# A vision tower on one core: new instruction order in the first attention, and edits to the second attention's set-up, residual and weight loads

### What does this kernel compute?

```
h = patch_tokens(x)                                  # 128 images, 169 tokens, 128 features
h = h + lsh_attention(layernorm(h))                  # "first attention", stage lsh
h = h + ffn(layernorm(h))                            # "second attention" (att) and experts (moe)

def lsh_attention(x):                                # 8 heads of 16
    q, v = x @ Wq + bq, x @ Wv + bv
    bucket = bits of ([q, 1] @ hyperplanes >= 0)     # 5 bits per head and token
    scores = q @ q.T / sqrt(128)
    same = bucket_i == bucket_j
    return softmax(scores * (30 + same)) @ v

def ffn(x):
    o = softmax(q @ k.T / 4) @ v @ Wo + bo
    t = layernorm(x + o) * g + b
    expert = argmax(softmax(t @ gate_W + gate_b))    # one of 8
    return gate * (gelu(t @ W1[expert] + b1) @ W2[expert] + b2)
```

### What was edited?

In the first attention the order of the pieces changes on all five engines: projections, means, numerators, exponentials and centring move to other places of the step, some run one or two pairs further ahead (so `cent` has three buffers instead of two, and the lead is 6 steps instead of 4), and the epsilon is added where ScalarE copies the variance row, which takes one VectorE operation out of `guess`. In the second attention the set-up's loads are split over two queues and its clearing over VectorE (ahead of the wait for the loads) and GpSimd; the residual is turned straight from `hT` instead of from a copy made by DMA, the two 41-column parts first and then the two 128-column parts; and the experts' weights are loaded at step 42 instead of step 64.

```diff
--- before.py
+++ after.py
-        cent = [n.sb(f"cent{p}", [128, N2]) for p in range(2)]
+        cent = [n.sb(f"cent{p}", [128, N2]) for p in range(3)]
-        LEAD, LAG, LOOP0 = 4, 3, 6
+        LEAD, LAG, LOOP0 = 6, 3, 6
                 def step(s):
                     i = s.i
-                    if s.has(3):
...
-                        sp.dma_start(std_dram[p, 0:N2].rearrange("(r c) -> r c", c=VC), rstd[:]).then_inc(sem("std_st"), 16)
-                    if s.has(-2):
-                        p = s.mod(-2, 2)
...
                     if s.has(0):
                         keys_max(s, 0, 1)
-                    if s.has(3):
...
                         sp.dma_start(den[:], den_dram[p].rearrange("(r c) -> r c", c=26)).then_inc(sem("den"), 16)
+                    if s.has(1):
+                        store_max(s, 0)
                     if s.has(4):
-                        sp.wait_ge(sem("vrow"), i + 5)
+                        p = s.mod(4, 2)
+                        sp.wait_ge(sem("rs"), (i + 5) * NEWTON_OPS)
...
+                        sp.dma_start(std_dram[p, 0:N2].rearrange("(r c) -> r c", c=VC), rstd[:]).then_inc(sem("std_st"), 16)
+                    if s.has(5):
+                        sp.wait_ge(sem("vrow"), i + 6)
...
                         sp.dma_start(vc[:], vrow[:]).then_inc(sem("vc"), 16)
-                    if s.has(1):
-                        keys_max(s, 1, 0)
                     if s.has(-1):
                         p = s.mod(-1, 2)
...
                         sp.dma_start(rec_dram[p].rearrange("(r c) -> r c", c=26), rec[:]).then_inc(sem("rec_st"), 16)
+                    if s.has(1):
+                        keys_max(s, 1, 0)
+                    if s.has(4):
+                        p = s.mod(4, 2)
...
+                        sp.dma_start(rsb[p][:], std_dram[p, 0:N2].rearrange("(o c) -> o c", o=1).broadcast_to(
+                            [128, N2])).then_inc(sem(f"rsb{p}"), 16)
+                    if s.has(-1):
+                        p = s.mod(-1, 2)
+                        sp.wait_ge(sem("rec_st"), 16 * i)
...
+                            sp.dma_start(rbc[p][64 * g:64 * g + 64, :], rec_dram[p].rearrange(
...
                     if s.has(1):
                         store_max(s, 1)
                 steps(sp, LEAD, LAG, LOOP0, step)
...
                 def project(s):
-                    p, x = s.i + 2, xh[s.mod(2, 3)][:, :, 0:T]
+                    p, x = s.i + 3, xh[s.mod(3, 3)][:, :, 0:T]
...
                 def mean(s):
-                    after(pe, sem("vrow"), s.i + 4)
-                    until(pe, sem("ve"), s.i + 1, PAIRS)
-                    mm(g2[:, 0:N2], mean_w[:], h_of(s.i + 4), start=True, stop=True).then_inc(sem("mean"), 1)
+                    after(pe, sem("vrow"), s.i + 6)
+                    until(pe, sem("ve"), s.i + 2, PAIRS)
+                    mm(g2[:, 0:N2], mean_w[:], h_of(s.i + 6), start=True, stop=True).then_inc(sem("mean"), 1)
...
                 def step(s):
-                    if s.has(2):
-                        project(s)
-                    if s.has(4):
-                        mean(s)
                     if s.has(1):
                         scores(s, 0)
                     if s.has(-1):
                         weighted(s, -1, 1)
+                    if s.has(1):
+                        values(s)
                     if s.has(2):
                         planes(s)
                     if s.has(1):
-                        values(s)
                         buckets(s, 1, 1)
-                    if s.has(4):
+                    if s.has(5):
                         variance(s)
                     if s.has(1):
                         maxima(s, 0)
+                    if s.has(-2):
+                        numerators(s)
+                    if s.has(1):
                         scores(s, 1)
                     if s.has(0):
                         weighted(s, 0, 0)
-                    if s.has(-2):
-                        numerators(s)
+                    if s.has(6):
+                        mean(s)
                     if s.has(2):
                         buckets(s, 2, 0)
+                    if s.has(3):
+                        project(s)
                     if s.has(1):
                         maxima(s, 1)
                 steps(pe, LEAD, LAG, LOOP0, step)
...
                 def step(s):
-                    if s.has(-1):
-                        exponentials(s, -1, 1, 1)
-                    if s.has(2):
-                        with_bias(s)
-                    if s.has(4):
+                    if s.has(5):
                         square(s)
                     if s.has(0):
                         exponentials(s, 0, 0, 0)
@@ -791,16 +789,21 @@
                         outputs(s, -1, 1)
                     if s.has(1):
                         v_copy(s)
-                        same(s, 1, 1)
                     if s.has(0):
                         exponentials(s, 0, 0, 1)
-                    if s.has(4):
+                    if s.has(1):
+                        same(s, 1, 1)
+                    if s.has(5):
                         v_row(s)
                     if s.has(0):
+                        exponentials(s, 0, 1, 0)
                         outputs(s, 0, 0)
-                        exponentials(s, 0, 1, 0)
                     if s.has(2):
                         same(s, 2, 0)
+                    if s.has(0):
+                        exponentials(s, 0, 1, 1)
+                    if s.has(3):
+                        with_bias(s)
                 steps(act, LEAD, LAG, LOOP0, step)
 
...
                 def center(s):
-                    dve.wait_ge(sem("mean"), s.i + 5)
-                    after(dve, sem("sq"), s.i + 3)
-                    after(dve, sem("xh"), s.i + 3)
-                    nc.vector.tensor_tensor(cent[s.mod(4, 2)][:], h_of(s.i + 4), g2[:, 0:N2],
+                    dve.wait_ge(sem("mean"), s.i + 7)
+                    after(dve, sem("sq"), s.i + 4)
+                    after(dve, sem("xh"), s.i + 4)
+                    nc.vector.tensor_tensor(cent[s.mod(6, 3)][:], h_of(s.i + 6), g2[:, 0:N2],
                                             ALU.subtract).then_inc(sem("cent"), 1)
...
-                    nth = s.i + 4
...
-                    nc.vector.tensor_scalar(var[:], vc[:], EPS_LN, None, ALU.add).then_inc(sem("vread"), 1)
-                    dve.wait_ge(sem("vread"), nth + 1)
-                    nc.vector.tensor_scalar(nbits[:], var[:].bitcast(I32), 1, None,
+                    nc.vector.tensor_scalar(nbits[:], vc[:].bitcast(I32), 1, None,
                                             ALU.arith_shift_right).then_inc(sem("seed"), 1)
+                    nc.vector.tensor_scalar(vneg[:], vc[:], -0.5, None, ALU.mult).then_inc(sem("seed"), 1)
                     dve.wait_ge(sem("seed"), 3 * nth + 1)
-                    nc.vector.tensor_scalar(vneg[:], var[:], -0.5, None, ALU.mult).then_inc(sem("seed"), 1)
                     nc.vector.tensor_scalar(rstd[:].bitcast(I32), nbits[:], -1.0, RSQRT_MAGIC, ALU.mult,
                                             ALU.add).then_inc(sem("seed"), 1)
...
                 def step(s):
-                    if s.has(4):
-                        center(s)
                     if s.has(1):
                         products(s, 0)
                         row_max(s, 0)
@@ -890,18 +889,21 @@
                         signs(s)
                     if s.has(1):
                         max_rows(s, 0)
+                    if s.has(3):
+                        normal(s)
+                    if s.has(-2):
+                        divide(s)
+                    if s.has(-1):
+                        reciprocals(s)
+                    if s.has(1):
                         products(s, 1)
                         row_max(s, 1)
-                    if s.has(3):
-                        normal(s)
-                    if s.has(4):
+                    if s.has(6):
+                        center(s)
+                    if s.has(1):
+                        max_rows(s, 1)
+                    if s.has(5):
                         guess(s)
-                    if s.has(-1):
-                        reciprocals(s)
-                    if s.has(-2):
-                        divide(s)
-                    if s.has(1):
-                        max_rows(s, 1)
                 steps(dve, LEAD, LAG, LOOP0, step)
...
                 def step(s):
-                    if s.has(3):
+                    if s.has(0):
+                        for x in range(2):
+                            less_max(s, 0, x)
+                    if s.has(4):
                         newton(s)
                     if s.has(0):
                         for x in range(2):
-                            less_max(s, 0, x)
+                            less_max(s, 1, x)
                     if s.has(-3):
                         residual(s)
-                    if s.has(0):
```

(98 more changed lines are left out.)

28 lines of the change are left out of this document (13 added, 15 removed).

### Where does the old version spend its time?

How to read it: one execution, slowest core, us unless ns; L and a number is a source line. 1 busy time by engine, 2 the same in 40 slices (tenths; PEclk the granted TensorE clock), 3 DMA queues, 4 the chain that set the end, 5 groups by cost and what they waited for, 6 DMA issues and landing times. The chain is left out here.

```text
span 3269.8 us, 91878 instructions
## 1 busy us (share of the span) xinstructions
PE 2734.5 (84%) x33498; PEld 1798.8 (55%) x33499; DVE 2029.9 (62%) x3964; ACT 1617.2 (49%) x2625; POOL 1698.2 (52%) x2918
## 2 busy tenths in 40 slices
PE   3995787787778778773999999999999994688887
PEld 2442444444444444441566666666666663577776
DVE  8895767667777776772455555555655553455554
ACT  3553556656556566651455555555555541344443
POOL 4883666666666666662134444444444445333333
PEclk8997889889999998985899999999999996899999
DMA  6221444444444445441012222222222222455554
GB/s 249 109 87 41 135 136 137 140 142 141 141 141 136 137 140 144 140 152 37 20 50 62 66 64 66 64 65 63 67 63 65 65 64 96 147 180 180 178 178 144
DMA packets 227231, 362.39 MB, mean 111 GB/s; under 512 B 66480, under 2 KB 132144, under 8 KB 225712
## 3 DMA queue, kind: packets, MB, share of 16 engines
q1 hardware_dynamic: 210480, 308.29, 31.3%
q0 software_dynamic: 15232, 37.98, 3.2%
q10 hardware_dynamic: 1152, 11.08, 0.8%
HBM read 299.40 MB, written 46.57 MB: 106 GB/s over the span
## 5 line engine op out<-in xcount | busy, mean ns | idle before, releaser
L915 POOL TENSOR_TENSOR lsh_scr<-lsh_scr,lsh_nmb 128x507 f32<-128x507 f32 x512 | 589.5, 1184 | 267.0 <-DMA lsh_nmb<-maxima 262.2
L1432 DVE TENSOR_REDUCE att_nmx<-att_s 128x6 f32<-128x1014 f32 x256 | 311.3, 1216 | 322.7 <-PE att_s L1169 317.8
L815 DVE SCALAR_TENSOR_TENSOR lsh_scr<-lsh_fac,lsh_s 128x2028 f32<-128x2028 bf16 x128 | 290.2, 2267 | 187.6 <-PE lsh_s L603 187.6
L1338 ACT ACTIVATE att_prob<-att_s 128x1014 f32<-128x1014 f32 x256 | 260.3, 1017 | 191.6 <-PE att_s L1169 190.3
L734 ACT ACTIVATE lsh_scr<-lsh_scr 128x1014 f32<-128x1014 f32 x256 | 267.1, 1044 | 139.1 <-POOL lsh_scr L915 138.9
L1607 POOL DMA_INDIRECT t_sorted<-att_rows,att_dest x192 | 189.6, 987 | 270.1 <-DVE att_dest L1535 223.1
L1764 POOL DMA_INDIRECT out<-moe_ys,moe_ids x176 | 170.1, 967 | 297.2 <-DVE moe_ys L1864 292.4
L823 DVE TENSOR_REDUCE lsh_nm<-lsh_scr 128x12 f32<-128x2028 f32 x128 | 290.2, 2268 | 4.4
L750 ACT ACTIVATE lsh_fac<-lsh_s,lsh_col 128x2028 bf16<-128x2028 f32 x128 | 249.0, 1945 | 6.8 <-PE lsh_s L603 5.1
L1801 PE MATMUL moe_y<-hT,moe_hid 128*128 x1408 | 202.7, 287 | 44.5 <-issue 39.1
L229 PE MATMUL tok_pst<-tok_xg,tok_w 128*128 128x384 f32 (+1 forms) x520 | 194.0, 530 | 41.6 <-DMA tok_w<-in_wtok 29.7
(11 more groups left out here) (259 smaller groups left out, 6577.0 us busy)
## 6 DMA issues: line engine op xcount, KB each, us to landing
lsh_nmb<-maxima SPq DMA_DIRECT2D x128, 676.0 KB, 4.5
moe_w<-in_w SPq DMA_DIRECT2D x176, 256.0 KB
lsh_nmb<-maxima SPq DMA_DIRECT2D x256, 169.0 KB, 5.0
moe_xs<-t_sorted SPq DMA_DIRECT2D x176, 129.0 KB
att_rb<-reciprocals SPq DMA_DIRECT2D x64, 338.0 KB
tok_blk<-in_xblk SPq DMA_DIRECT2D x14, 896.0 KB, 4.6
hT<-in_ximg ACTq DMA_DIRECT2D x8, 1352.0 KB, 7.7
tok_pat<-in_xpatch SPq DMA_DIRECT2D x13, 832.0 KB, 6.2
```

What stands on the lines that cost most here:

```text
L815: nc.vector.scalar_tensor_tensor(scr[s.mod(1, 2)][im][:], fac[:], 30.0, ps_s[:, :, 0:3 * T], ALU.add, ALU.mult).then_inc(sem("stt"), 1)
L915: nc.gpsimd.tensor_tensor(v, v, nmb[im][:, :, j, :], ALU.add).then_inc(sem("sub"), 1)
L1338: fn(prob[im][:, j:j + 2, :], ps_s[:, j:j + 2, 0:3 * T], ACT.Exp, scale=scale).then_inc(sem("exp"), 1)
L1432: nc.vector.tensor_reduce(nmx[im][:, :, 32 * j + D:32 * j + D + 33:32].rearrange("p x j -> p j x"), ps_s[:, j:j + 2, 0:3 * T].rearrange("p ...
```

### What were the times without the change?

| | |
|---|---|
| time, median of 3 | 3270.46 us (3260.77 to 3278.55) |
| profiled execution | 3271.7 us, span 3269.8 us |
| mean granted clock of TensorE | 0.929 |
| busy over the span | PE 84%, weight load 55%, VectorE 62%, ScalarE 49%, GpSimd 52% |

### Faster or slower?

Change in run time: -3.5%.

The kernel after takes 3155.58 us, median of 4 (3149.75 to 3161.59), against 3270.28 us for the kernel before, median of 4 in the same series. The ratio is 0.965, 95% interval 0.9617 to 0.9684: faster by 115 us. The profiled execution has a span of 3147.9 us and a mean granted clock of 0.950.

The account below looks back on a forecast made before the run. The prediction took a loop through the one set of score banks to bound the first attention, with no engine full. It summed 3270 - 95 - 12 - 12 - 3 = 3148 us, range 3100 to 3205.

Parts of the forecast that it names:

- the score banks: First attention: a loop through the one set of score banks over TensorE, ScalarE and VectorE bounds it, 17.45 us a pair.
- TensorE nearly full: First attention: after saving 1.6 us a pair, over some 62 pairs, TensorE's work would nearly fill the period.
- the way to a slower kernel: Single in-order DMA queue delays the maxima, GpSimd and the exponentials by 2.5 us a pair, giving 3300 us; slower 0.04.
- a new period of 15.8 us: First attention: 1.6 us off the 17.45 us read from one pair, which would give 15.85 us.
- The term for the first attention: New order: -100 us over some 62 pairs, less 5 us for two more steps of lead, so -95 us.
- The transposes: Second attention: each loses one change of shape, 0.19 us, times 64 is 12 us, since TensorE is full there.
- The set-up: Second attention's set-up, 25 us: loads over two queues with the clearing beside them should save about 12 us.
- The weights' earlier load: Experts' weights loaded earlier, during the second attention: worth some 3 us.

### Why was the prediction right, and which of its terms were not?

**The main cause.** The kernel became 115 us faster, and 67.5 us of that are the first attention's new order: with only the second attention's edits it takes 3223.1 us. The other 48 us are those edits: 28 us of them the regrouped transposes and 14 us the set-up. Before the change TensorE's order made the one set of score banks wait. By the means over the pairs, VectorE was done with the second image's row maxima 4.4 us before TensorE started the next scores (after the change: 0.6 us). The first image's scores started 2.75 us after their `fac` was ready, and `fac` started 1.27 us after its buckets. After the change these are 0.15 and 0.07 us, 3.8 us a pair taken out of the loop of scores, product, buckets and `fac`. The period fell only by 1.06 us, from 18.47 to 17.41. Most of the rest came back as waiting of ScalarE: the second image's `fac` started 2.74 us after its buckets instead of 0.49, behind an exponential that waits for GpSimd. That the score banks paced the kernel before is read from its trace (the row maxima went into the queue 0.10 us after they were ready); no run moved TensorE's order alone, so this step is argued and not shown.

**Where the rest of that gain went.** It was forecast that the new order would save 1.6 us a pair, with TensorE nearly full behind it. The next bound is instead a loop through the single in-order DMA queue, 17.5 us long: denominators' store, its landing, the maxima's store, its landing, the maxima's read, GpSimd, exponential, output copy. Lengthening that loop by one more issue of 0.4 us made the kernel 26 us slower (3181.8 us), 20 us of it in the first attention by the profile. Moving one exponential, so that the second image's `fac` started 1.31 instead of 2.74 us after its buckets, gave nothing (3152.3 us). Moving the variance behind the numerators, so that the maxima were ready earlier and lay in the queue for 3.12 us instead of 1.62, gave nothing either (3157.7 us), although VectorE there waited 116.9 us for the denominators between 500 and 1300 us instead of 49.5: that wait is not the bound. Putting the maxima's store back ahead of the denominators' read shortened the queue's part by 0.56 us and gave 29 us (3126.2 us): the change's own order of the queue costs that much. The prediction had named the queue only as the way to a slower kernel, by 2.5 us a pair; it is real as a bound and was mis-sized as a danger of this order. With another order of the same DMAs it does come: with the maxima's read ahead of the denominators' the kernel took 3459.4 us.

The Trainium skill, "DMA: Bandwidth & Descriptors", section on the anatomy of one DMA, says of a DMA issued by GpSimd that most of its fixed cost, about 2 us, is the wait for the write's receipt at the target. The trace agrees in kind for SyncE's queue: in one period the read behind a store to DRAM was issued 3.65 us after that store, whose issue took 0.53 us, and such a landing stands twice in this loop.

**One pair read as the mean.** The prediction took the period from one pair, 17.45 us, and the mean was 18.47 us; the pair shown was one of those at full clock, which took 17.3 us on average by the variance row's copies, while the others took 19.0. It forecast a new period of 15.8 us. Single pairs of the kernel after do show that (911.01 to 926.82 us is 15.8), next to others of 19. The term for the first attention, -95 us, measured -67.5 us.

**The transposes.** Forecast as one change of shape less, 0.19 us, 12 us in all. Grouped by shape the block takes 0.99 us instead of 1.52; ungrouped again, still without the copy, the kernel is 28 us slower (3183.8 us). The change of shape was sized right: 0.20 us are saved where the two 128-column transposes follow each other (0.64 us together instead of twice 0.42). What the prediction left out is the larger part, 0.34 us: the two 41-column transposes write to different halves of the partitions, and once they are neighbours they run at the same time (four passes in 0.42 us, where two took 0.41). The Trainium skill, "TensorEngine Tiling (Array Packing)", section on key properties, says both: different tiles of the array work in parallel, and a change of tiling mode drains it. The starts in the trace agree with both.

**The set-up.** Loads over two queues with the clearing beside them were forecast to save 12 us, and the set-up fell by 24.9 - 10.8 = 14 us. This term was sized right.

**The weights' earlier load.** Forecast 3 us. At the experts' start nothing is seen of it: from the last pair's destinations to their first instruction it was 18.0 us before (2765.8 to 2783.8) and is 18.6 after (2644.8 to 2663.4). In the second attention 40 us went by the traces, 28 of them with the transposes. Of the other 12, 7 us lie ahead of the first transposes and are not the change's. That stretch took 145.2 us in the profile before and 138.2 after, but it also took 137.9 us in a kernel with the old second attention and 145.4 in one with the new; the long ones had 54 us at half clock and the short ones 35. The last 4 to 5 us lie in the last pairs. With the transposes ungrouped again it is 1085.1 us from the first to the last of them, against 1089.7 in the kernel before, which issued the weight load there (at 2715.4 us) and whose two pairs behind it took 11.6 and 14.7 us against 11.0 and 10.7. Both the load and the copy by DMA are gone from that place, and no run parts the two.

**The sum.** 95 + 12 + 12 + 3 = 122 us were forecast, 67.5 + 48 = 115.5 us came. The total is right because the first attention gave 27 us less and the part behind it 21 us more than forecast; the two misses cancel.

**The clock.** From 300 to 1400 us TensorE's time at half clock (1.2 instead of 2.4 GHz) fell from 176 to 96 us, a granted clock of 0.92 and 0.96. After the change the clock does not set the time: the variance moved behind the numerators brought half clock down to 55 us, for no time (3157.7 us against 3155.6). For the kernel before it is open how much of the 67.5 us went through the clock. Counted from one copy of the variance row to the next, pairs without half clock took 17.3 us before and 17.1 after, and the others 19.0 and 17.6: most of the gain lies in pairs with half clock. Counted from one denominators' store to the next it is 18.2 and 17.6 us without, 18.6 and 17.3 with it, and both kinds gained. A spare mean of 1.5 us where TensorE stood idle for 1.6 us a pair brought half clock down to 133 us for no time (3273.8 us). But the pairs that still had half clock took 1.2 us longer with it, by the variance row, so it does not decide.

### What carries over to other kernels?

Before pricing a new order, close every loop that goes over DRAM, and add the waits of the in-order DMA queue between its parts; the gain of reordering the busy engines ends where that loop begins. Ask of each DMA in a single queue whose landing stands ahead of it, and who reads it in order: one more DMA issue of 0.4 us in the loop cost 26 us here, and the maxima's read put ahead of the denominators' cost 304 us. Take a period from many steps and not from one, and when matmuls are regrouped, look for two that can run side by side and not only for changes of shape.

### What was not expected of the hardware?

Two 41-column transposes into different halves of the PSUM partitions overlap fully when they are neighbours, and not at all with a 128-column one between them: four passes took 0.42 us, as two did before, and with the saved change of shape that was 0.53 us a pair and 28 us of the kernel. A granted clock that rises from 0.96 to 0.98, with 28 us less of TensorE's busy time over 1100 us, may leave the time as it is when the queue sets the pace.
